# Routed rows scattered in three groups, and the attention's last output product in halves with its scales spread by TensorE

## The chip, the cores and the metric

One core of one Trainium2 chip. The time is device microseconds of one execution of the whole program, read as the median of several runs.

## What is computed

The input X is 4 batches of 512 tokens with 256 features. Two layers follow one another, each normalised ahead and behind and added to its input:

```python
x = x + _layernorm(_L0_attn_ref(_layernorm(x, axis=-1), ...), axis=-1)
x = x + _layernorm(_L0_ffn_ref(_layernorm(x, axis=-1), ...), axis=-1)
```

The first layer is a linear attention. The second is the one that the change touches: causal softmax attention with 32 query heads of 64 features over 8 key/value heads, its output product with `wo`, and then a mixture of 8 experts that takes the best two experts of each token:

```python
attn = jax.nn.softmax(scores, axis=-1)
out = jnp.einsum('bhqk,bhkd->bhqd', attn, v)
return out @ wo
...
h = x + attention(rmsnorm(x, ln1_w), wq, wk, wv, wo)
return h + moe(rmsnorm(h, ln2_w), gate_w, w1, w2, w3)
```

`moe` takes softmax(t @ gate_w), the top two experts of each token with their shares, relu(t @ w1) * (t @ w3), a product with w2, and the sum over the two experts.

## The kernel before

The program has five stages, one behind the other with a barrier between them: `layer_one`, `attention`, `route`, `experts`, `combine`. Only `attention` changes. It runs through 16 **pairs** t = 0 to 15; a pair is two key/value heads of one batch, so b = t // 4 is the batch and k = t % 4 the pair in it. A pair is eight **units** o = 0 to 7: four blocks of 128 queries (u) for each of its two heads (par). The order of every engine inside a unit is a list of words written by hand (`AGENDA`, L812 on), from which each engine takes its own part:

- TensorE: `score` (two matmuls per query head in a part high and a part low, L986 and L987), `turn` (transposes of the probabilities, L1051), `mix` (probabilities times v, L1061), `proj` (projections for what comes next, L973), `rows` (the output product of the pair before, four matmuls per 128 tokens, L995), and `inverse` (a transpose of the reciprocals of the softmax sums, L1085).
- ScalarE: the exponentials (L1138) and most copies out of PSUM. VectorE: the running minimum (L1337), half of the copies, `add_rows` (L1344), which adds an output block to the residual z, the reciprocals (L1503) and their copy to SBUF (L1508), and in batches 1 to 3 the routing of the batch before.
- GpSimd (POOL): everything in its program order. In each pair it splits k, q and the weights of what comes next into a high and a low part (`split_k`, `split_q`, `split_weights`), scales the mixed heads by the reciprocals (`scale`, L1262, one instruction for each par), and issues the indirect DMAs that scatter the routed rows of the batch before into `slot_rows` (`scatter`, L1279). The scores of the next unit 0 wait on TensorE for POOL's `k_split` and `q_split`.
- SyncE (SP): weight loads, and `spread`, which writes the reciprocals from SBUF to DRAM (L888) and reads them back, broadcast over 64 partitions, by four DMAs (L894) into `scales`.

A batch has eight scatters, one for each 128 tokens and each of the two experts. Before, they go in two groups of four: the first in pair k = 3 of the next batch, between `split_weights("wq0")` and `split_k(t, 0)`, the second at the same place in the pair behind it (k = 0). Both groups of batch 2 are issued in the last pair, t = 15. After each group POOL waits for all its DMAs to land:

```python
            def scatter(b, c):
                ...
                for i in range(TS):
                    pool.indirect_dma_start(dram["slot_rows"], ...).then_inc(scattered, 16)
                pool.wait_ge(scattered, 16 * TS * (TOPK * (b - 1) + c + 1))
```

`set_tokens` (L1270) writes the token numbers of the batch into the rows that are scattered; it stands at the start of pair k = 1, behind `free_rows`, which gives the row buffer back.

Behind the last pair there is nothing left to run beside: POOL scales par 0 and par 1 of pair 15 (L1262 twice; par 1 waits for the SP round trip of its reciprocals), TensorE computes the last four output blocks (`rows(ALL, u)`, each of four matmuls over both pars, in the banks of the scores), turns the finished z blocks and multiplies them with the gate weights (`turn_z` L1029, `make_logits` L1038), and VectorE adds the blocks, takes the logits (L1538) and routes batch 3 in a long chain of small instructions. `route` and `experts` start from its result.

Of the kernel before, what the change touches and what calls it, by code (L numbers as in the profile page):

```python
# [8 lines left out]
ALU = mybir.AluOpType  # L9
# [7 lines left out]
P = 128  # L17
# [665 lines left out]
def attention(nc, dram, keep):  # L683
# [9 lines left out]
    with ExitStack() as ctx:  # L693
# [28 lines left out]
        probsT = sb("probsT", [P, 4, GR * P])  # L722
        outT = sb("outT", [P, 2, 2, S])
# [59 lines left out]
        rows_added = sem("rows_added")  # L783
        routing_loaded = sem("routing_loaded")
# [38 lines left out]
        ]  # L823
        PROJECTIONS = ["qa1", "qb1", "k", "qa0", "qb0", "v", "turnv"]
        AHEAD = len(PROJECTIONS) - PROJECTIONS.index("k")
        USES = [tuple(step.split()) for unit in AGENDA for step in unit if step.split()[0] in ("proj", "rows", "inverse", "zturn", "logit", "rank")]
        POOL_STEPS, POOL_STEPS_FIRST = 21, 12
# [25 lines left out]
        def steps(t, o):  # L853

            for what, which in (step.split() for step in AGENDA[o]):
                if skipped(t, (what, which)) or what == "score" and is_last(t) and o == 7:
                    continue
                yield what, int(which) if which.isdigit() else which
# [17 lines left out]
        def _(sp):  # L876
# [20 lines left out]
            def pair(t):  # L897
                if not is_last(t) and not (isinstance(t, int) and t == ALL - 2):
                    for x in ("wkv", "wq0"):
                        at_least(sp, w_split[x], t, 1, 2)  # L900
                        load(x, t + 2)
                spread(t, 0)
                if not is_last(t) and not (isinstance(t, int) and t == ALL - 2):
                    at_least(sp, w_split["wq1"], t, 1, 2)
                    load("wq1", t + 2)
                spread(t, 1)
# [28 lines left out]
        def _(pe):  # L935
            def free_bank(t, use):

                before = [u for u in USES[:USES.index(use)] if not skipped(t, u)]
                if not before:
                    at_least(pe, proj_taken, t, len(PROJECTIONS), AHEAD)  # L940
                    at_least(pe, inverse_taken, t, 2, 0)
                    return
                what, which = before[-1]
                if what == "zturn":
                    pe.wait_ge(zT_taken, 2 * (t // PAIRS - 1) + int(which) + 1)
                elif what == "logit":
                    pe.wait_ge(logits_taken, 2 * (t // PAIRS - 1) + int(which) + 1)
                elif what == "rank":
                    pe.wait_ge(ranks_taken, t // PAIRS)
                elif what == "proj":  # L950
                    at_least(pe, proj_taken, t, len(PROJECTIONS), projected(which) + 1)
                elif what == "rows":
                    at_least(pe, rows_added, t, UNITS, int(which) + 1 - UNITS)
                else:
                    at_least(pe, inverse_taken, t, 2, int(which) + 1)
# [34 lines left out]
            def rows(t, u, bank=PROJ):  # L990
# [3 lines left out]
                for x in range(2 * 2):  # L994
                    last = pe.matmul(ps[:, bank, 0:D], scaledT[:, x // 2, x % 2, u * P:(u + 1) * P],  # L995
                                     wo[:, bass.ds((t - 1) % PAIRS * 4 + x, 1), :].rearrange("p k n -> p (k n)"),
                                     start=(x == 0), stop=(x == 3))
                last.then_inc(rows_in_psum, 1)

# [96 lines left out]
            over_pairs(pe, lambda t, b, k: [unit(t, b, k, o) for o in range(2 * UNITS)])  # L1096
            pe.wait_ge(exp_done, 32 * ALL)
            pe.wait_ge(inverse_taken, 2 * ALL)
            pe.wait_ge(rows_added, (ALL - 1) * UNITS)
            pe.wait_ge(gate_scaled, 2)  # L1100
            rows(ALL, 0, SCORES + 0)
            rows(ALL, 1, SCORES + 1)
            turn_z(0)
            rows(ALL, 2, SCORES + 2)
            turn_z(1)
            make_logits(0)
            rows(ALL, 3, SCORES + 3)
# [91 lines left out]
        def _(pool):  # L1199
            pool.memset(inverse[:], 0.0).then_inc(cleared, 1)  # L1200
            pool.memset(ones[:], 1.0).then_inc(ones_set, 1)
# [71 lines left out]
            def scatter(b, c):  # L1273

                pool.wait_ge(tokens_set, b)
                pool.wait_ge(rows_copied, 2 * b)
                pool.wait_ge(slots_ready, b)
                for i in range(TS):
                    pool.indirect_dma_start(dram["slot_rows"], bass.IndirectOffsetOnAxis(slots[:, c, i:i + 1], 0),  # L1279
                                            t_rows[:, i, c, :], None).then_inc(scattered, 16)  # L1280
                pool.wait_ge(scattered, 16 * TS * (TOPK * (b - 1) + c + 1))
# [6 lines left out]
            def pair(t, b, k):  # L1288
                if routes(b) and k == 1:
                    if b > 1:  # L1290
                        free_rows(b - 1)
                    set_tokens(b)
# [5 lines left out]
                if not is_last(t):  # L1298
                    split_weights("wkv", t, 10)
                    split_weights("wq0", t, 11)  # L1300
                    if routes(b) and k == 3:
                        scatter(b, 0)
                    if k == 0 and b > 1:
                        scatter(b - 1, 1)
# [4 lines left out]
                else:  # L1309
                    scatter(b, 0)  # L1310
                    scatter(b, 1)
# [9 lines left out]
            scale(ALL - 1, 1)  # L1321
# [4 lines left out]
        def _(dve):  # L1326
# [202 lines left out]

            for h in range(GR):  # L1530
                largest(0, 0, h)
            over_pairs(dve, pair)
            for u in range(UNITS):
# [586 lines left out]
```

## Time and profile before

| | |
|---|---|
| median of 3 runs | 1405.38 us (1404.77 to 1405.68) |
| profiled execution, its own time | 1407.04 us |
| its span | 1405.2 us |
| mean granted TensorE clock, of full speed | 0.961 |
| TensorE busy in the span | 1265.5 us, 90% |
| VectorE, ScalarE, POOL busy | 863.1, 841.8, 696.3 us |

The profile's times count from the start of the span. The attention runs from about 109 us to 928 us, the routing of what is left to about 947 us, the experts from there on. The profiled execution took 1.84 us more than its span, and 1.66 us more than the median of the runs.

### The profile page before, as it was taken

Reading aid. Unit: us, or ns where it says so; the run is one execution under the profiler, and the core shown is the slowest. Engines: PE = TensorE matmul, PEld = TensorE weight load, DVE = VectorE, ACT = ScalarE, POOL = GpSimd, SP = SyncE. Lnnn points to the kernel's source line nnn. Section 1 sums busy time; section 2 is a strip of 40 time slices with the busy share of each in tenths; the row PEclk is TensorE's granted clock in tenths of the full one; section 3 lists DMA queues with packets and bytes.
Section 4 is the critical chain, followed back from the end, with each engine's and each line's share of the span. In section 5 each row is a group of like instructions: output and inputs, shape, how many; then the busy total and the mean of one; then the engine's idle time right before and its main releaser. Section 6 shows DMA issues by size and latency. Waiting matters only on the chain. (4 is left out here: it accounts for less than half of the span.)

```text
span 1405.2 us, 26302 instructions
## 1 busy us (share of the span) xinstructions
PE 1265.5 (90%) x8588; PEld 1047.0 (75%) x8588; DVE 863.1 (61%) x2347; ACT 841.8 (60%) x2157; POOL 696.3 (50%) x710
## 2 busy tenths in 40 slices
PE   6965999999999999999998999718999999999990
PEld 3643777777777777777776777518999999999990
DVE  4672555555567655577554586347777777777753
ACT  4563666666665665656665666316666666677653
POOL 4626777767766686776777667221222211212210
PEclk9987999999999999999999999958999999999995
DMA  9933111111111202111111110146766666666624
GB/s 271 270 94 115 33 52 32 46 42 44 39 54 35 66 24 61 39 46 47 47 54 39 42 44 21 56 136 218 210 209 206 207 203 200 201 201 202 208 46 127
DMA packets 131874, 150.52 MB, mean 107 GB/s; under 512 B 8256, under 2 KB 118208, under 8 KB 131776
## 3 DMA queue, kind: packets, MB, share of 16 engines
q1 hardware_dynamic: 123616, 139.05, 32.1%
q0 software_dynamic: 8160, 10.26, 4.2%
q8 instruction: 49, 0.80, 0.2%
q14 instruction: 49, 0.40, 0.1%
HBM read 117.14 MB, written 32.15 MB: 106 GB/s over the span
## 5 line engine op out<-in xcount | busy, mean ns | idle before, releaser
L1138 ACT ACTIVATE probs<-ps,shift 128x256 f32<-128x256 f32 (+3 forms) x512 | 267.0, 528 | 166.1 <-DVE shift L1337 160.5
L1337 DVE CUSTOM_DVE_ANT_0 ps<-ps,causal 128x256 f32<-128x256 f32 (+3 forms) x512 | 244.0, 511 | 192.0 <-PE ps L987 183.3
L1756 PE MATMUL ps<-rowsT_high,w_high 128*128 128x256 f32 x736 | 211.1, 287 | 2.3 <-DVE rowsT_low L1891 1.8
L1864 POOL DMA_INDIRECT sum_rows<-result,token x46 | 71.9, 1563 | 282.4 <-ACT result L1821 275.4
L1756 PE MATMUL ps<-rowsT_high,w_low 128*128 128x256 f32 x736 | 208.2, 283 | 0.0
L1756 PE MATMUL ps<-rowsT_low,w_high 128*128 128x256 f32 x736 | 208.0, 283 | 0.0
L986 PE MATMUL ps<-k_high,q_parts 128*128 128x256 f32 (+3 forms) x512 | 182.7, 370 | 13.4 <-issue 9.9
L1884 DVE TENSOR_TENSOR w_low<-w_raw,w_high 128x512 fp32r<-128x512 f32 x276 | 180.7, 684 | 14.0 <-ACT w_high L1799 14.0
L1051 PE MATMUL ps<-ident,probs 128*128 128x128 f32 x1280 | 183.1, 277 | 3.3 <-DVE probsT L1492 2.5
L1799 ACT CAST w_high<-w_raw 128x512 fp32r<-128x512 f32 x276 | 160.3, 616 | 25.2 <-PEq L1547 23.1
L1061 PE MATMUL ps<-probsT,v 128*64 128x256 f32 x1280 | 167.7, 390 | 2.6 <-DVE probsT L1492 2.2
L1051 PEld LDWEIGHTS ps<-ident,probs 128*128 128x128 f32 x1280 | 143.9, 141 | 32.7 <-issue 18.8
L987 PE MATMUL ps<-k_low,q_parts 128*128 128x256 f32 (+3 forms) x512 | 158.7, 323 | 0.0
L1756 PEld LDWEIGHTS ps<-rowsT_high,w_high 128*128 128x128 f32 x736 | 139.1, 189 | 2.9 <-DVE rowsT_low L1891 2.2
L1756 PEld LDWEIGHTS ps<-rowsT_high,w_low 128*128 128x128 f32 x736 | 140.0, 190 | 0.0
L1756 PEld LDWEIGHTS ps<-rowsT_low,w_high 128*128 128x128 f32 x736 | 139.9, 190 | 0.0
L1492 DVE COPY probsT<-ps 128x512 f32<-128x512 f32 x160 | 110.0, 687 | 47.8 <-PE ps L1051 47.4
L1061 PEld LDWEIGHTS ps<-probsT,v 128*64 128x64 f32 x1280 | 79.7, 136 | 75.7 <-issue 32.4
L995 PE MATMUL ps<-wo,scaledT 128*128 128x256 f32 x512 | 125.5, 390 | 7.2 <-POOL scaledT L1262 6.5
L986 PEld LDWEIGHTS ps<-k_high,q_parts 128*128 128x128 f32 x512 | 97.3, 190 | 44.4 <-issue 35.3
L1899 DVE TENSOR_TENSOR product<-relu,ps 128x512 f32<-128x512 f32 x92 | 62.6, 681 | 95.5 <-ACT relu L1810 95.5
L995 PEld LDWEIGHTS ps<-wo,scaledT 128*128 128x128 f32 x512 | 98.1, 195 | 22.0 <-issue 7.6
(201 smaller groups left out, 2733.4 us busy)
## 6 DMA issues: line engine op xcount, KB each, us to landing
w_raw<-in_w SPq DMA_DIRECT2D x69, 1024.0 KB, 5.0
slot_rows<-zeros SPq DMA_DIRECT2D x10, 1677.0 KB, 20.5
scales<-row_scales SPq DMA_DIRECT2D x128, 128.0 KB, 3.2
wq_raw<-in_wq SPq DMA_DIRECT2D x32, 256.0 KB, 2.8
rows<-slot_rows SPq DMA_DIRECT2D x23, 258.0 KB, 4.8
wkv_raw<-in_wkv SPq DMA_DIRECT2D x16, 256.0 KB, 2.8
x<-in_x SPq DMA_DIRECT2D x4, 512.0 KB, 6.0
wo<-in_wo SPq DMA_DIRECT2D x1, 2048.0 KB, 11.1
```

The costliest lines, as they stand in the source:

```text
L986: pe.matmul(ps[:, SCORES + h, 0:n], q_parts[:, par, h, at], k_high[:, par, 0:n], start=True, stop=False)
L987: pe.matmul(ps[:, SCORES + h, 0:n], q_parts[:, par, h, at], k_low[:, par, 0:n], start=False, stop=True).then_inc(scores_in_psum, 1)
L995: last = pe.matmul(ps[:, bank, 0:D], scaledT[:, x // 2, x % 2, u * P:(u + 1) * P], wo[:, bass.ds((t - 1) % PAIRS * 4 + x, 1), :].rearrange ...
L1051: last = pe.transpose(ps[:, TURN + n % 2, h * P:(h + 1) * P], probs[:, u % 2, h, j * P:(j + 1) * P], ident[:])
L1061: last = pe.matmul(ps[a * HD:(a + 1) * HD, MIX, 0:2 * P].rearrange("p (m q) -> p m q", q=P), v[:, j, par * HD:(par + 1) * HD], heads[:, a] ...
L1138: act.activation(probs[:, u % 2, h, 0:n], ps[:, SCORES + h, 0:n], ACT.Exp, bias=shift[:, u % 2, h:h + 1], scale=-1.0, accum_out=total[:, p ...
L1337: dve.tensor_tensor_reduce(bank, bank, causal[:, S - n:S], -float(HD) ** -0.5, -NEG, ALU.add, ALU.min, shift[:, u % 2, h:h + 1]).then_inc( ...
L1492: dve.tensor_copy(probsT[:, (n + 2 * par) % 4, :], ps[:, TURN, :]).then_inc(turned_taken[0], 1)
L1756: last = pe.matmul(ps[:, UP + m % 4, at:at + BLK], parts[x][a][:, par, c, m * P:(m + 1) * P], rowsT[b][:, par, c * BLK:(c + 1) * BLK], sta ...
L1799: act.copy(parts[x][0][:, par, i, k], raw[x][:, i, k]).then_inc(high_ready[x], 1)
L1864: pool.indirect_dma_start(dram["sum_rows"], bass.IndirectOffsetOnAxis(token[:, par, h:h + 1], 0), result[:, par, h, :], None, compute_op=A ...
L1884: dve.tensor_tensor(parts[x][1][:, par, i, k], raw[x][:, i, k], parts[x][0][:, par, i, k].bitcast(F32), ALU.subtract)\
```

## The change

It has two parts.

**Scatters.** The eight scatters of a batch go in three groups of 3, 3 and 2 (`GROUPS`), in pair k = 3 and the two pairs behind it (k = 0 and k = 1). In the last pair all three groups of batch 2 follow each other, each with its wait for landing. `set_tokens` stands ahead of the first group, and `free_rows` behind the last.

**The attention's end.** For the last par of the last pair there is no round trip through DRAM and no scale on POOL. A constant `spreader` (16 rows, from the identity, made by POOL at the start of the stage) lets TensorE spread the transposed reciprocals over the partitions into the two `TURN` banks (`spread_inverse`, eight matmuls of 128 columns with 16 rows), and VectorE multiplies `outT` by PSUM in one instruction (`scale_last`). The last output blocks are computed in halves (`half_rows`): par 0 of all four blocks first, each into its own bank, then par 1 of each. In the last unit (`LAST_UNIT`) `rows 3` of the pair before stands first instead of behind `inverse 1`.

```diff
+        spreader = sb("spreader", [UNITS * GR, UNITS * GR, HD])
...
+        LAST_UNIT = ["rows 3", "invert 1", "turn 0", "inverse 1", "mix 0"]
...
-            for what, which in (step.split() for step in AGENDA[o]):
-                if skipped(t, (what, which)) or what == "score" and is_last(t) and o == 7:
+            for what, which in (step.split() for step in (LAST_UNIT if is_last(t) and o == 7 else AGENDA[o])):
+                if skipped(t, (what, which)):
...
-                spread(t, 1)
+                if not is_last(t):
+                    spread(t, 1)
...
+            def half_rows(u, par):
+
+                for m in range(2):
+                    last = pe.matmul(ps[:, SCORES + u, 0:D], scaledT[:, par, m, u * P:(u + 1) * P],
+                                     wo[:, (PAIRS - 1) * 4 + 2 * par + m, :], start=(par + m == 0), stop=(par + m == 2))
+                if par:
+                    last.then_inc(rows_in_psum, 1)
+
+            def spread_inverse():
+
+                pe.wait_ge(spreader_set, 1)
+                pe.wait_ge(inverse_taken, 2 * ALL)
+                pe.wait_ge(turned_taken[0], ALL * TURNS)
+                pe.wait_ge(turned_taken[1], ALL * TURNS)
+                for m in range(2):
+                    for u in range(UNITS):
+                        n = (2 * u + m) * 2
+                        last = pe.matmul(ps[:, TURN + m, u * P:(u + 1) * P], spreader[:, n:n + 2, :].rearrange("k a p -> k (a p)"), inverseT[:],
+                                         start=True, stop=True)
+                last.then_inc(spread_in_psum, 1)
...
+            spread_inverse()
             pe.wait_ge(exp_done, 32 * ALL)
-            pe.wait_ge(inverse_taken, 2 * ALL)
-            pe.wait_ge(rows_added, (ALL - 1) * UNITS)
+            pe.wait_ge(scaled[0], ALL)
+            for u in range(UNITS):
+                half_rows(u, 0)
+            pe.wait_ge(scaled[1], ALL)
             pe.wait_ge(gate_scaled, 2)
-            rows(ALL, 0, SCORES + 0)
-            rows(ALL, 1, SCORES + 1)
+            half_rows(0, 1)
+            half_rows(1, 1)
             turn_z(0)
-            rows(ALL, 2, SCORES + 2)
+            half_rows(2, 1)
             turn_z(1)
             make_logits(0)
-            rows(ALL, 3, SCORES + 3)
+            half_rows(3, 1)
...
+            pool.tensor_copy(spreader[:], ident[0:UNITS * GR, 0:UNITS * GR].unsqueeze(2).to_broadcast([UNITS * GR, UNITS * GR, HD]))\
+                .then_inc(spreader_set, 1)
...
-            def scatter(b, c):
-
-                pool.wait_ge(tokens_set, b)
-                pool.wait_ge(rows_copied, 2 * b)
-                pool.wait_ge(slots_ready, b)
-                for i in range(TS):
+            GROUPS = (0, 3, 6, TS * TOPK)
+
+            def scatter(b, g):
+
+                if g == 0:
+                    pool.wait_ge(tokens_set, b)
+                    pool.wait_ge(rows_copied, 2 * b)
+                    pool.wait_ge(slots_ready, b)
+                for n in range(GROUPS[g], GROUPS[g + 1]):
+                    i, c = n % TS, n // TS
                     pool.indirect_dma_start(dram["slot_rows"], bass.IndirectOffsetOnAxis(slots[:, c, i:i + 1], 0),
                                             t_rows[:, i, c, :], None).then_inc(scattered, 16)
-                pool.wait_ge(scattered, 16 * TS * (TOPK * (b - 1) + c + 1))
+                pool.wait_ge(scattered, 16 * (TS * TOPK * (b - 1) + GROUPS[g + 1]))
...
-                if routes(b) and k == 1:
-                    if b > 1:
-                        free_rows(b - 1)
-                    set_tokens(b)
...
                     if routes(b) and k == 3:
+                        set_tokens(b)
                         scatter(b, 0)
-                    if k == 0 and b > 1:
-                        scatter(b - 1, 1)
+                    if k < 2 and b > 1:
+                        scatter(b - 1, k + 1)
+                    if k == 1 and b > 1:
+                        free_rows(b - 1)
...
                 else:
-                    scatter(b, 0)
-                    scatter(b, 1)
+                    set_tokens(b)
+                    for g in range(3):
+                        scatter(b, g)
                 scale(t, 0)
...
-            scale(ALL - 1, 1)
...
+            def scale_last():
+
+                dve.wait_ge(spread_in_psum, 1)
+                dve.wait_ge(mixed_taken, 8 * ALL)
+                dve.wait_ge(rows_in_psum, (ALL - 1) * UNITS)
+                dve.tensor_tensor(scaledT[:, 1], outT[:, 1], ps[:, TURN:TURN + 2, :], ALU.mult).then_inc(scaled[1], 1)
...
             over_pairs(dve, pair)
+            scale_last()
```

How the instructions move, at three places. POOL in pair 7 (k = 3), from the last weight split to the k split; before:

```order
L1219 CAST wq_high<-wq_raw 128x512 [waits wkv_split,proj_in_psum,wq0_loaded]
L1220 TENSOR_TENSOR wq_low<-wq_raw,wq_high 128x512 [waits pool_step2]
L1279 DMA slot_rows<-t_rows,slots 16640x258 [waits wq0_split,slots_ready,rows_copied,tokens_set]
L1279 DMA slot_rows<-t_rows,slots 16640x258 x3
L1234 CAST k_high<-k_raw 64x512 [waits scattered_early,proj_taken]
```

and now:

```order
L1303 COPY t_rows<-token_ids 128x8 [waits wq0_split,routing_loaded]
L1316 DMA slot_rows<-t_rows,slots 16640x258 [waits rows_copied,slots_ready,tokens_set]
L1316 DMA slot_rows<-t_rows,slots 16640x258 x2
L1267 CAST k_high<-k_raw 64x512 [waits scattered_early,proj_taken]
L1268 CAST k_high<-k_raw 64x512 [waits pool_step2]
```

One scatter has gone out and the small copy has come in; in pair 8 (k = 0) one scatter goes out too and nothing comes in. POOL in pair 9 (k = 1), where nothing stood at this place before, now has:

```order
L1253 TENSOR_TENSOR wq_low<-wq_raw,wq_high 128x512 [waits pool_step2]
L1316 DMA slot_rows<-t_rows,slots 16640x258 [waits wq0_split]
L1316 DMA slot_rows<-t_rows,slots 16640x258
L1267 CAST k_high<-k_raw 64x512 [waits scattered_early,proj_taken]
L1268 CAST k_high<-k_raw 64x512 [waits pool_step2]
```

The two last scatters of the batch stand ahead of the k split there, which waits for their landing. POOL at the end of the last pair, before:

```order
L1279 DMA slot_rows<-t_rows,slots 16640x258 [waits q_split,slots_ready,rows_copied,tokens_set]
L1279 DMA slot_rows<-t_rows,slots 16640x258 x3
L1279 DMA slot_rows<-t_rows,slots 16640x258 [waits rows_copied,slots_ready,tokens_set,scattered_early]
L1279 DMA slot_rows<-t_rows,slots 16640x258 x3
L1262 TENSOR_TENSOR scaledT<-outT,scales 128x1024 [waits rows_in_psum,mixed_taken,scattered_early,scales_loaded0]
L1262 TENSOR_TENSOR scaledT<-outT,scales 128x1024 [waits scaled0,rows_in_psum,scales_loaded1,mixed_taken]
```

and now:

```order
L1303 COPY t_rows<-token_ids 128x8 [waits q_split,routing_loaded]
L1316 DMA slot_rows<-t_rows,slots 16640x258 [waits rows_copied,slots_ready,tokens_set]
L1316 DMA slot_rows<-t_rows,slots 16640x258 x2
L1316 DMA slot_rows<-t_rows,slots 16640x258 [waits scattered_early]
L1316 DMA slot_rows<-t_rows,slots 16640x258 x2
L1316 DMA slot_rows<-t_rows,slots 16640x258 [waits scattered_early]
L1316 DMA slot_rows<-t_rows,slots 16640x258
L1295 TENSOR_TENSOR scaledT<-outT,scales 128x1024 [waits rows_in_psum,mixed_taken,scattered_early,scales_loaded0]
```

There is one landing wait more ahead of the scale of par 0, and the scale of par 1 is gone. TensorE at the attention's end, before:

```order
L1051 MATMUL ps<-ident,probs 128x128 [waits exp_done] x3
L1085 MATMUL ps<-ident,inverse 128x128 [waits inverse_ready,rows_added]
L995 MATMUL ps<-wo,scaledT 128x256 [waits scaled1,scaled0,inverse_taken]
L995 MATMUL ps<-wo,scaledT 128x256 x3
L1061 MATMUL ps<-probsT,v 64x256 [waits mixed_taken,turned_by_act]
L1061 MATMUL ps<-probsT,v 64x256
L995 MATMUL ps<-wo,scaledT 128x256 [waits gate_scaled,scaled0,rows_added,scaled1,inverse_taken,exp_done]
L995 MATMUL ps<-wo,scaledT 128x256 x3
```

and now:

```order
L1002 MATMUL ps<-wo,scaledT 128x256 [waits scaled1,scaled0,rows_added]
L1002 MATMUL ps<-wo,scaledT 128x256 x3
L1079 MATMUL ps<-ident,probs 128x128 [waits exp_done,turned_by_act]
L1079 MATMUL ps<-ident,probs 128x128 [waits exp_done] x3
L1113 MATMUL ps<-ident,inverse 128x128 [waits inverse_ready,rows_added]
L1089 MATMUL ps<-probsT,v 64x256 [waits mixed_taken,turned_by_act]
L1089 MATMUL ps<-probsT,v 64x256
L1024 MATMUL ps<-inverseT,spreader 128x128 [waits turned_by_dve,turned_by_act,inverse_taken,spreader_set]
L1024 MATMUL ps<-inverseT,spreader 128x128 x7
L1010 MATMUL ps<-wo,scaledT 128x256 [waits scaled0,exp_done]
L1010 MATMUL ps<-wo,scaledT 128x256 x7
L1010 MATMUL ps<-wo,scaledT 128x256 [waits gate_scaled,scaled1]
```

The output product of the pair before stands ahead of the last transposes, the spreading matmuls follow the last mix, and the first eight of the last product's sixteen matmuls wait for par 0 alone.

## Rows read from the trace of the kernel before

**Rows 1.** The page: busy time of each engine in the span

```profile
PE 1265.5 (90%) x8588; PEld 1047.0 (75%) x8588; DVE 863.1 (61%) x2347; ACT 841.8 (60%) x2157; POOL 696.3 (50%) x710
```

**Rows 2.** Who waited for whom, TensorE, 160 to 900 us: total us, times, longest

```profile
PE ps L986 <- issue: 9.9, 5, 2.8
```

**Rows 3.** Timeline of TensorE: start us, us, engine line op [idle before <-releaser]

```profile
504.77 0.47 PE L986 MATMUL ps<-k_high,q_parts 128*128 128x512 f32 x1 [1.62 <-issue]
...
553.99 0.47 PE L986 MATMUL ps<-k_high,q_parts 128*128 128x512 f32 x1 [2.82 <-issue]
...
749.59 0.47 PE L986 MATMUL ps<-k_high,q_parts 128*128 128x512 f32 x1 [1.05 <-issue]
...
754.11 0.47 PE L986 MATMUL ps<-k_high,q_parts 128*128 128x512 f32 x1 [2.81 <-issue]
```

**Rows 4.** Timeline of POOL behind the first and last scatter group outside the last pair

```profile
491.26 0.60 POOL L1234 CAST k_high<-k_raw 64x512 fp32r<-64x512 f32 x1 [3.04 <-DMA slot_rows<-t_rows,slots]
...
740.66 0.60 POOL L1234 CAST k_high<-k_raw 64x512 fp32r<-64x512 f32 x1 [4.34 <-DMA slot_rows<-t_rows,slots]
```

**Rows 5.** Timeline of POOL and TensorE in pair 9 (k = 1)

```profile
561.70 0.20 POOL L1270 COPY t_rows<-token_ids 128x8 f32<-128x8 f32 x1 [0.26 <-POOL scaledT L1262]
...
588.63 0.60 POOL L1234 CAST k_high<-k_raw 64x512 fp32r<-64x512 f32 x1 [5.71 <-ACT k_raw L1123]
...
600.75 1.29 POOL L1251 TENSOR_TENSOR q_parts<-q_raw,q_parts 64x512 fp32r<-64x512 f32 x1 [0.18 <-POOL q_parts L1249]
...
605.06 0.39 PE L986 MATMUL ps<-k_high,q_parts 128*128 128x512 f32 x1
```

**Rows 6.** Timeline of TensorE at the attention's end

```profile
894.47 0.66 PE L1051 MATMUL ps<-ident,probs 128*128 128x128 f32 x4
...
895.97 1.99 PE L995 MATMUL ps<-wo,scaledT 128*128 128x256 f32 x8 [0.51 <-DVE inverseT L1508]
897.89 0.65 PE L1061 MATMUL ps<-probsT,v 128*64 128x256 f32 x4
905.05 6.20 PE L995 MATMUL ps<-wo,scaledT 128*128 128x256 f32 x16 [6.51 <-POOL scaledT L1262]
...
911.31 1.89 PE L995 MATMUL ps<-wo,scaledT 128*128 128x256 f32 x8
...
913.62 1.97 PE L995 MATMUL ps<-wo,scaledT 128*128 128x256 f32 x8
```

**Rows 7.** Timeline of POOL in the last pair

```profile
875.38 1.01 POOL L1279 DMA_INDIRECT slot_rows<-t_rows,slots  x1 [0.92 <-POOL q_parts L1251]
...
884.84 0.96 POOL L1279 DMA_INDIRECT slot_rows<-t_rows,slots  x1 [4.64 <-DMA slot_rows<-t_rows,slots]
...
888.63 0.96 POOL L1279 DMA_INDIRECT slot_rows<-t_rows,slots  x1 [0.30 <-issue]
898.26 2.34 POOL L1262 TENSOR_TENSOR scaledT<-outT,scales 128x1024 f32<-128x1024 f32 x1 [8.67 <-PE ps L995]
902.57 2.34 POOL L1262 TENSOR_TENSOR scaledT<-outT,scales 128x1024 f32<-128x1024 f32 x1 [1.97 <-DMA scales<-row_scales]
```

**Rows 8.** Stretches: length; busy PE, PEld, DVE, ACT, POOL; granted clock; DMA share; GB/s

```profile
901.00:905.00 4.00, 0.00 (x0) 0.00 (x0) 0.00 (x0) 0.00 (x0) 2.34 (x1) 0.79 0.11 29
905.00:907.00 2.00, 1.95 (x5) 1.62 (x6) 0.00 (x0) 0.00 (x0) 0.20 (x1) 0.50 0.00 0
...
911.00:913.00 2.00, 2.00 (x12) 1.71 (x11) 0.85 (x2) 0.37 (x1) 0.00 (x0) 1.00 0.00 0
```

**Rows 9.** Timeline of VectorE at the attention's end

```profile
895.63 0.28 DVE L1508 COPY inverseT<-ps 16x128 f32<-16x128 f32 x1 [0.62 <-PE ps L1085]
...
915.63 0.42 DVE L1344 TENSOR_TENSOR z<-z,ps 128x256 f32<-128x256 f32 x1 [1.51 <-PE ps L995]
...
917.73 0.19 DVE L1538 COPY logits<-ps 128x32 f32<-128x32 f32 x1 [1.22 <-PE ps L1038]
```

**Rows 10.** Timeline of POOL at the attention's start

```profile
112.41 0.61 POOL L1219 CAST wkv_high<-wkv_raw 128x512 fp32r<-128x512 f32 x1 [2.63 <-DMA wkv_raw<-in_wkv]
```

More of the change, by code:

```diff
@@ L783, in attention @@
         rows_added = sem("rows_added")
+        spreader_set = sem("spreader_set")
+        spread_in_psum = sem("spread_in_psum")
         routing_loaded = sem("routing_loaded")
@@ L826, in attention @@
         USES = [tuple(step.split()) for unit in AGENDA for step in unit if step.split()[0] in ("proj", "rows", "inverse", "zturn", "logit", "rank")]
+        LAST_USES = [tuple(step.split()) for unit in (*AGENDA[:-1], LAST_UNIT) for step in unit if step.split()[0] in ("proj", "rows", "inverse", "zturn", "logit", "rank")]
         POOL_STEPS, POOL_STEPS_FIRST = 21, 12
@@ L936, in free_bank @@
             def free_bank(t, use):
-                before = [u for u in USES[:USES.index(use)] if not skipped(t, u)]
+                uses = LAST_USES if is_last(t) else USES
+                before = [u for u in uses[:uses.index(use)] if not skipped(t, u)]
                 if not before:
@@ L988, in score, with rows @@
                           start=False, stop=True).then_inc(scores_in_psum, 1)
-            def rows(t, u, bank=PROJ):
+            def rows(t, u):
                 at_least(pe, scaled[0], t, 1, 0)
@@ L994, in rows @@
                 for x in range(2 * 2):
-                    last = pe.matmul(ps[:, bank, 0:D], scaledT[:, x // 2, x % 2, u * P:(u + 1) * P],
+                    last = pe.matmul(ps[:, PROJ, 0:D], scaledT[:, x // 2, x % 2, u * P:(u + 1) * P],
                                      wo[:, bass.ds((t - 1) % PAIRS * 4 + x, 1), :].rearrange("p k n -> p (k n)"),
```

## The prediction

> **What bounds the kernel now.** The page comes first: TensorE is busy 90% of the span, every other engine 61% or less [rows 1]. A gain must therefore come from places where TensorE stands still, or runs slowly. The list of who waited for whom shows how little it stands still inside the attention: over 740 us the only large item is "issue" ahead of the scores, 9.9 us in five waits, the longest 2.8 [rows 2]. The timeline gives their places: 1.62 us in pair 7, 2.82 in pair 8, 1.05 and 2.81 in pair 12 [rows 3], and by the total another 1.6 in pair 11. These are exactly the pairs in which POOL issues four scatters ahead of `split_k`, and TensorE resumes when POOL's second q split is done: in pair 9 that split ends 600.75 + 1.29 = 602.04, 13.4 us behind the k cast at 588.63 [rows 5]; in pair 7 the k cast is at 491.26 [rows 4], plus 13.4 gives 504.67, and TensorE starts at 504.77. So "issue" stands for POOL here. The other place is the attention's end, where nothing runs beside: TensorE waits 6.51 us for POOL's second scale and then needs 6.20 us for two output blocks [rows 6], at a granted clock of 0.50 of 2.4 GHz, which is 1.2 GHz [rows 8].
>
> **Scatters in pairs 7, 8, 11, 12.** One scatter costs POOL (888.63 - 884.84) / 3 = 1.26 us [rows 7]. Pairs 8 and 12 lose one: POOL reaches its k cast 1.26 us earlier, and the stalls there (2.82, and 1.05 + 2.81) are longer than that, so TensorE gets all of it, 2 x 1.26. Pairs 7 and 11 lose one scatter and gain `set_tokens`, which cost 562.09 - 561.70, about 0.4 us, a copy of 0.20 and its waits [rows 5]: 0.86 of stalls of 1.62 each, 2 x 0.86. What POOL waits behind the last scatter (3.04 to 4.34 us [rows 4]) is the way of the last DMA, and I leave it as it is. Sum: 4.2 us. Bounds: nothing, if landing takes 1.3 us longer, as between the ends of rows 4; all 9.9 if it takes that much less in the long stalls. I take 4.2, since nothing changes for the last DMA.
>
> **Scatters in pairs 9 and 13.** Two are new. POOL ended its weight split at 588.63 - 5.71 = 582.92 and waited for k [rows 5]. Now it starts 0.4 earlier (no `set_tokens`), issues after 0.92 [rows 7], is through at 583.45 + 1.26 + 0.97 = 585.7, and waits 3.0 to 4.3 for landing: k cast at 588.7 to 590.0 instead of 588.63. TensorE took the third score at 605.06, 3.0 us behind the end of the q split [rows 5]. A delay of 0.1 to 1.4 lies inside that. Cost nothing; the cover is those 3.0 us, and beyond them each us costs one.
>
> **The attention's end, what is late first.** `rows 3` now stands first in the last unit, where TensorE is free at 894.47 [rows 6]. At 8 records in about 1.9 us it ends at 896.4. Behind it the four turns (0.66), the transpose, and VectorE's 0.42 for the sum [rows 9], ahead of the reciprocal; before, from the start of the turns to the end of VectorE's copy of the transposed reciprocals took 895.91 - 894.47 = 1.44 [rows 6, 9], so now 896.4 + 1.44 plus 0.3 for VectorE's order = 898.2. The last mix (0.65 [rows 6]) fits before that. The spread is 8 matmuls of 128 columns: half the columns of 8 products, which as four products took 1.89 (8 records [rows 6]), so again about 1.9, and it ends at 900.1. The trace has no matmul with 16 rows of weights; bounds are 1.3 (twice the 0.66 of four 128-column transposes [rows 6]) and twice 1.9 at the low clock. I take 1.9.
>
> **POOL in the last pair.** It must still scale par 0. Scatters: first issue at 875.38 + 0.4 = 875.8; three end 2 x 1.26 + 0.96 later, 879.3; landing wait 4.64 to the next issue [rows 7]: 883.9; three end at 887.4; wait again: 892.1; two end at 894.3; then the wait for landing and the hand-over, 3.0 to 4.3 [rows 4]: 897.3 to 898.6, middle 897.9. Before, the same instruction stood waiting for `rows 3` until 898.26 [rows 7], so a third wait in the queue costs nothing against before, but it takes the place of the wait removed: without it POOL could start at 896.7. With 2.34 us and the hand-over of 0.14 (902.57 + 2.34 to 905.05 [rows 6, 7]) the half products begin at 900.4, just behind the spread. VectorE's last scale has 1024 elements; at most four times the 0.42 us that 256 take [rows 9], 1.7 us: 900.2 to 901.9, while par 0 keeps TensorE busy for half of the product, some 3.5 us, until 903.9. It is hidden.
>
> **The end's sum.** TensorE starts the last product at 900.4 instead of 905.05: 4.7 us. The product itself took from 905.05 to 913.62 + 1.81 = 915.4, 10.4 us, the first two blocks at the low clock (6.20 for 16 records, against 1.89 for 8 later [rows 6]). The clock was granted in full still at first and fell during the idle stretch 901 to 905 (0.79 in the mean [rows 8]). Now there is no idle stretch but for a few tenths, so all four blocks run at 2.4 GHz: 4 x 1.75 plus 0.8 for what stands between them = 7.8. That is 2.6 less. What follows the last block (2.1 us from its sum at 915.63 to the logits at 917.73 [rows 9]) and all of the routing, a chain on VectorE, stay as they are, and the experts begin that much earlier. Sum of the end: 7.3 us; bounds 4.7 (clock as before) less 1.3 for POOL's landing, so 3.4, and 7.6 if the spread and not POOL decides.
>
> **Small things.** `spreader` is one POOL copy of 1024 elements; the 1024-element product takes 2.34 [rows 7], and POOL waits 2.63 for a weight load there [rows 10]: nothing. If it took longer, the excess would delay the first projection one for one. SP's five DMAs that go (one store, four loads) had only POOL's second scale waiting for them, counted above.
>
> **Sum.** 4.2 + 7.3 = 11.5 us off the profiled execution: 1407.04 - 11.5 = 1395.5. That execution stood 1.66 above the median of the runs, so for the median 1405.38 - 11.5 = **1393.9 us**.
>
> **A rule of the skill beside this.** The landing waits of 3.0 to 4.6 us are what the groups pay for [rows 4, 7]. The Trainium skill (DMA: Bandwidth & Descriptors, Anatomy of one DMA — SWDGE (gpsimd) path) fits a GpSimd DMA as 2.0 us plus its bytes by 436e3, for one scatter of 132 KB an estimated 2.3 us, nearly all of it completion, which every group that is waited for pays anew; that speaks against a third group. By 2.3 us a wait, POOL would be free before `rows 3` is done and the sum would be 0.3 us larger; the waits of this trace are longer, and the sum goes by them.
>
> **Rivals.** (A) *The clock stays low.* The last product again starts at 1.2 GHz, because something idles after the last exponentials. For it: before, it fell in the idle stretch in front of this product [rows 8]. Against: that stretch is gone. It keeps 4.7 of 7.3: 1396.5. By the Trainium skill (TensorE: Matmul & The Clock Gate, Part 1) the throttled state is the default and activity releases it, which would favour this if the spread's 16-row matmuls count for little; no row has such a matmul. (B) *The middle pays nothing*, as landings take longer, or pairs 9 and 13 give back what the others win: 1405.38 - 7.3 = 1398.1. For it: landing spreads over 1.3 us [rows 4]. Against: it takes over 3.0 us of slack. (C) *POOL's third wait decides.* If each wait of the last pair is 1.3 us longer (the spread of rows 4), POOL is 3.9 late: 1397.8. (D) *The change doesn't do what it says*: with three waits POOL's scale of par 0 ends only when that of par 1 did before (904.9 [rows 7]), the halves all wait for it after an idle stretch as long as before's, and pairs 7 to 12 give under 2 us: 1403.5 to 1405.4, no change. It takes landings 1.5 us longer than in rows 4 and 7. (E) *Slower.* Landing grows by x in every group, since the scatters now meet other weight loads. In pairs 7, 8, 11, 12 it costs x each, in 9 and 13 x less at least 1.6 (3.0 of slack less 1.4), in the last pair 3x: 9x - 3.2. To end over 0.2% slower it must eat 11.5 and 2.8 more: x from 1.9 us. With 2.0 it gives 1408.7. No landing among rows 4 and 7 is over 1.6 us longer than the shortest.
>
> **Chances.** Forecast 0.70; A 0.08, B 0.10, C 0.06, D 0.04, E 0.02. A measurement of this kernel can tell about 0.2% (2.8 us) from no change. Faster by more than that hold the forecast and A to C: 0.94; D is the same: 0.04; E slower: 0.02. The range: below the forecast, more of the 9.9 us may go (3 us); above, A, C and B end at 1398.1, with a few tenths for the measurement. So 1390.9 to 1398.6, which leaves out D, E and mixtures of the others.
>
> **What would show it.** In the new profile: "issue" ahead of the scores near 5.7 us instead of 9.9, none of it in pairs 9 and 13; POOL's k cast in pair 7 about 0.9 us, in pair 8 about 1.3 us closer to ScalarE's k copy; POOL's first scale of pair 15 starting 3 to 4.3 us behind the last scatter, not behind `rows 3`; granted clock 1.00 through the whole last product; the logits copy 11 to 12 us earlier than 917.73; equal lengths from there. Wrong would be: a clock of 0.5 in the last product (A), stalls at the old length (B), the first halves starting later than 901 less what the middle won (C, D).

## The result

The changed kernel takes 1390.84 us in the median of 4 runs (1389.27 to 1392.33), against 1405.53 (4 runs, 1404.77 to 1407.62) for the kernel before. The ratio of the runs is 0.9886, its 95% interval 0.9868 to 0.9904 (the two medians alone give 0.9895, which lies in it). The interval is clear of 1, so the kernel is faster, as forecast, but by 14.7 us where 11.5 were forecast, and the median lies just below the range's lower end of 1390.9. The profiled execution took 1391.16 us, its span 1389.3.

Where did the 15.9 us between the two spans go? POOL scales a par once in each half pair, so the starts of that instruction are milestones that stand in both traces. Par 1 of pair 14 starts at 858.70 instead of 867.55: 8.85 us came out of the middle, where 4.2 were forecast. From there to VectorE's copy of the logits it takes 901.46 - 858.70 = 42.76 instead of 917.73 - 867.55 = 50.18: 7.42 at the end, where 7.3 were forecast. From the logits to the end of the span 487.8 us pass, against 487.5.

### The middle

TensorE's waits ahead of the scores, in the list of who waited for whom (160 to 900 us), answer to [rows 2]:

```profile
PE ps L993 <- issue: 3.1, 4, 1.4
```

They are 3.1 us and not the 5.7 that the forecast left. POOL's k casts in pairs 7, 8, 11 and 12 show why, in its timeline of the changed kernel; they answer to [rows 4]:

```profile
490.90 0.60 POOL L1267 CAST k_high<-k_raw 64x512 fp32r<-64x512 f32 x1 [3.76 <-DMA slot_rows<-t_rows,slots]
...
537.84 0.60 POOL L1267 CAST k_high<-k_raw 64x512 fp32r<-64x512 f32 x1 [2.31 <-DMA slot_rows<-t_rows,slots]
...
685.20 0.60 POOL L1267 CAST k_high<-k_raw 64x512 fp32r<-64x512 f32 x1 [3.98 <-DMA slot_rows<-t_rows,slots]
...
731.75 0.60 POOL L1267 CAST k_high<-k_raw 64x512 fp32r<-64x512 f32 x1 [1.92 <-DMA slot_rows<-t_rows,slots]
```

The wait in brackets is the landing of the last scatter. In pairs 8 and 12 (second and fourth row) it is 2.31 and 1.92 us; before it was 3.32 and 4.34. There POOL gained the scatter and 1.0 and 2.4 us more. In pairs 7 and 11 it grew, from 3.04 and 3.62 to 3.76 and 3.98, and ate 0.72 and 0.36 of the 0.86 that the fewer scatters gave in each.

The other piece is in a row of the kernel before that the prediction did not look at. This is TensorE's timeline of the kernel before in pair 8, behind the wait of 2.82 us of [rows 3]:

```profile
555.00 3.46 PE L995 MATMUL ps<-wo,scaledT 128*128 128x256 f32 x8
```

and this its stretches (columns as in [rows 8]), the last three numbers being the granted clock, the DMA share and GB/s:

```profile
554.00:556.00 2.00, 2.00 (x7) 1.65 (x8) 1.11 (x3) 0.32 (x1) 1.64 (x2) 0.79 0.00 0
556.00:558.00 2.00, 2.00 (x6) 1.39 (x5) 0.29 (x2) 1.13 (x4) 0.25 (x1) 0.50 0.17 48
```

The clock was granted at 0.50, 1.2 GHz, and the product took 3.46 us. (The profile shows two records for each of these matmuls, so 8 records are four matmuls.) In the changed kernel, behind a wait of 0.56, the same product runs at full clock:

```profile
551.37 0.47 PE L993 MATMUL ps<-k_high,q_parts 128*128 128x512 f32 x1 [0.56 <-issue]
...
552.37 1.89 PE L1002 MATMUL ps<-wo,scaledT 128*128 128x256 f32 x8
```

That is 1.57 us that no list of idle time shows. Sum of the middle: 9.9 - 3.1 = 6.8 of waits and 1.6 of clock are 8.4 of the 8.85; the other 0.4 us are not placed. In pair 9 POOL waits for k as before, only shorter (5.71 in [rows 5]); the two new scatters are hidden:

```profile
584.40 0.61 POOL L1267 CAST k_high<-k_raw 64x512 fp32r<-64x512 f32 x1 [3.21 <-ACT k_raw L1154]
```

### The end

TensorE's timeline of the changed kernel, against [rows 6]:

```profile
885.60 1.99 PE L1002 MATMUL ps<-wo,scaledT 128*128 128x256 f32 x8
887.43 0.60 PE L1079 MATMUL ps<-ident,probs 128*128 128x128 f32 x4
888.36 0.30 PE L1113 MATMUL ps<-ident,inverse 128*128 128x128 f32 x1 [0.33 <-DVE inverse L1539]
888.71 0.65 PE L1089 MATMUL ps<-probsT,v 128*64 128x256 f32 x4
889.29 2.05 PE L1024 MATMUL ps<-inverseT,spreader 16*128 16x128 f32 x16
891.26 5.45 PE L1010 MATMUL ps<-wo,scaledT 128*128 128x256 f32 x24
```

`rows 3`, the turns, the transposed reciprocals, the last mix, the spread, and then without a gap the first 24 records of the last product, which are par 0 of four blocks and par 1 of two. Nothing idles for more than 0.33 us. The clock stays up (stretches as in [rows 8]):

```profile
891.00:893.00 2.00, 2.00 (x11) 1.70 (x11) 1.22 (x1) 0.00 (x0) 0.00 (x0) 1.00 0.00 0
893.00:895.00 2.00, 2.00 (x11) 1.77 (x10) 0.00 (x0) 0.00 (x0) 0.00 (x0) 1.00 0.00 0
```

POOL, against [rows 7], and VectorE, against [rows 9]:

```profile
873.97 0.96 POOL L1316 DMA_INDIRECT slot_rows<-t_rows,slots  x1 [3.35 <-DMA slot_rows<-t_rows,slots]
...
879.39 0.96 POOL L1316 DMA_INDIRECT slot_rows<-t_rows,slots  x1 [1.93 <-DMA slot_rows<-t_rows,slots]
...
887.89 2.34 POOL L1295 TENSOR_TENSOR scaledT<-outT,scales 128x1024 f32<-128x1024 f32 x1 [6.28 <-PE ps L1002]
```

```profile
891.37 1.22 DVE L1571 TENSOR_TENSOR scaledT<-outT,ps 128x1024 f32<-128x1024 f32 x1 [2.25 <-PE ps L1024]
...
901.46 0.19 DVE L1582 COPY logits<-ps 128x32 f32<-128x32 f32 x1 [1.21 <-PE ps L1066]
```

The third landing wait was not on the path: with landings of 3.35 and 1.93 instead of 4.64, POOL stood waiting 6.28 us for `rows 3`. The spread decided the start of the last product, at 891.26, and POOL's scale was over at 890.23. VectorE's scale took 1.22 us beside par 0. At the start of the attention the copy that makes `spreader` takes 1.03 us and lies in POOL's wait for its first weights:

```profile
109.66 1.03 POOL L1232 COPY spreader<-ident 16x1024 f32<-16x1024 f32 x1
```

### The profile page after: what moved, and what is told of

It reads as the page before. It is cut to its first block and busy times, and to the rows that moved or that the text cites. A ratio compares the mean times of both kernels' runs of the same rounds, so it can differ in the third digit from the quotient of the medians.

```text
span 1389.3 us, 26324 instructions
## 1 busy us (share of the span) xinstructions
PE 1263.1 (91%) x8604; PEld 1046.4 (75%) x8604; DVE 863.4 (62%) x2348; ACT 841.9 (61%) x2157; POOL 695.9 (50%) x710
## 5 line engine op out<-in xcount | busy, mean ns | idle before, releaser
L1002 PE MATMUL ps<-wo,scaledT 128*128 128x256 f32 x480 | 113.9, 380 | 0.1
L1816 PE MATMUL ps<-w_high,gatedT_high 128*128 128x256 f32 x368 | 105.0, 285 | 3.3 <-DVE gatedT_low L1949 1.2
```

The source lines that it names most:

```text
L1002: last = pe.matmul(ps[:, PROJ, 0:D], scaledT[:, x // 2, x % 2, u * P:(u + 1) * P], wo[:, bass.ds((t - 1) % PAIRS * 4 + x, 1), :].rearrange ...
L1816: last = pe.matmul(ps[:, DOWN + h, 0:D], gatedT[a][:, m, h * P:(h + 1) * P], parts["w2"][b][:, par, m, :], start=((m, a, b) == (0, 0, 0)), ...
```

## The experiments

Medians of the kernel before moved between the sets of runs: 1407.68, 1408.33 and 1406.67 beside the three sets below, 1405.53 above. So ratios are compared within a set, and positions inside a trace where they are finer. "Middle" is the stretch from POOL's first scale of the attention (174.31 in the trace of before) to par 1 of pair 14, 693.2 us before and 684.4 in the changed kernel. "End" is from there to the logits.

### The two halves of the change alone (first set)

**Scatters only.** The kernel before with the new `scatter`, `pair` and `GROUPS`:

```diff
+            GROUPS = (0, 3, 6, TS * TOPK)
...
                     if routes(b) and k == 3:
+                        set_tokens(b)
                         scatter(b, 0)
-                    if k == 0 and b > 1:
-                        scatter(b - 1, 1)
+                    if k < 2 and b > 1:
+                        scatter(b - 1, k + 1)
```

> Only the scatter part of the change (groups of 3, 3 and 2, set_tokens moved), the attention's end as before. Theory 1 (the middle of the attention gave twice what was predicted, because the long stalls of pairs 8 and 12 went nearly whole and pair 8 kept its clock): about 8.7 us less than before, 1396.8, with pair 8's product (8 records of L995) at 1.9 us instead of 3.46. Rival (the middle gave the predicted 4.2 and the excess came at the end): 1401.3.

1397.18 us (6 runs), ratio 0.9925 (0.9906 to 0.9944). Middle 683.5: 9.7 us less than before. End 49.7, against 50.2 before. Pair 8's product is fast again:

```profile
551.44 1.89 PE L995 MATMUL ps<-wo,scaledT 128*128 128x256 f32 x8
```

Theory 1 holds, the rival (1401.3) doesn't: the excess came in the middle.

**The end only.** The changed kernel with `scatter` and `pair` of before:

```diff
-            GROUPS = (0, 3, 6, TS * TOPK)
+            def scatter(b, c):
...
-                    if k < 2 and b > 1:
-                        scatter(b - 1, k + 1)
+                    if k == 0 and b > 1:
+                        scatter(b - 1, 1)
```

> Only the rewritten end, the scatters in two groups of four as before. Theory 1: the end gives the predicted 7.3 to 7.5 us, 1398.1, the stalls of pairs 7, 8, 11 and 12 stand as before (near 9.9 us), and pair 8's product is slow again wherever its stall is near 2.8 us. Rival: the end gives 10 us or more, 1395 or less.

1401.59 us (11 runs), ratio 0.9957 (0.9943 to 0.9971): 6.1 us less than the set's before. Its end takes 42.75, 7.43 less than before. Its middle takes 692.8, and the traces show two slow products instead of one, in TensorE's timeline:

```profile
552.40 0.47 PE L993 MATMUL ps<-k_high,q_parts 128*128 128x512 f32 x1 [1.90 <-issue]
553.41 3.55 PE L1002 MATMUL ps<-wo,scaledT 128*128 128x256 f32 x8
...
702.38 0.47 PE L993 MATMUL ps<-k_high,q_parts 128*128 128x512 f32 x1 [1.94 <-issue]
...
703.37 3.33 PE L1002 MATMUL ps<-wo,scaledT 128*128 128x256 f32 x8
...
753.00 0.47 PE L993 MATMUL ps<-k_high,q_parts 128*128 128x512 f32 x1 [2.75 <-issue]
```

The waits of 1.90 and 1.94 are followed by a slow product; the longer one of 2.75 is not: the product behind it takes 1.89 us. The two halves give 10.5 and 6.1 us of medians, together 16.6, and the whole gives 16.1 in the same set: they add up.

**The changed kernel again**, beside them and once more in the third set.

> The changed kernel once more, for a second trace of its landings. Theory 1 (the landing wait behind a group varies from execution to execution): the four waits ahead of the k cast, which were 3.76, 2.31, 3.98 and 1.92 us, come out otherwise by up to 1 us, the time within 2 us of 1390.8. Rival (second groups land sooner by their place or rows): again near 2 us in pairs 8 and 12 and near 4 in pairs 7 and 11.

> The changed kernel for the comparison with groups of 2, 3 and 3. Theory 1: 1390 to 1392; its two long landings in pairs 7 and 11 again (3.2 to 4.4 us) and short ones in 8 and 12 (1.9 to 2.6), so that the gain in the middle is again 7.5 to 9 us. Rival: landings of 3 to 4.3 in pairs 8 and 12 as before the change, and a middle of 4 to 6.

1391.56 us, ratio 0.988 (0.9857 to 0.9903), and 1390.23, ratio 0.9883 (0.9866 to 0.9899). The middle is 8.2 and 8.8 us shorter than before, and the landings keep their pattern: 4.09, 2.41, 4.32, 1.98 and 3.32, 2.68, 3.71, 2.49 in pairs 7, 8, 11, 12. That they vary by up to 1 us is true, but in pairs 8 and 12 they are shorter than in pairs 7 and 11 each time, as the rival said.

### How many scatters in which pair

**Groups of 2, 3, 3**, twice; **groups of 3, 4, 1**; and the **experts swapped**:

```diff
-            GROUPS = (0, 3, 6, TS * TOPK)
+            GROUPS = (0, 2, 5, TS * TOPK)
```

```diff
-            GROUPS = (0, 3, 6, TS * TOPK)
+            GROUPS = (0, 3, 7, TS * TOPK)
```

```diff
-                    i, c = n % TS, n // TS
+                    i, c = n % TS, 1 - n // TS
```

> The changed kernel with groups of 3, 4 and 1: four scatters again in pairs 8 and 12, three still in 7 and 11. Theory 1 (number of scatters ahead of the k cast): waits of TensorE in pairs 8 and 12 come back by 1.3 us each and by what the landing wait grows (from about 2.3 to 2.3 to 4.3), 2.5 to 6.5 us slower than the changed kernel, and where a wait passes about 2 us the product behind it may run at half clock, 1.6 us more. Rival (the tokens' copy and the split of the waits, not the number, made the gain): same as the changed kernel.

1398.70 us (4 runs), ratio 0.9935 (0.992 to 0.995). The changed kernel was not in this set; by the ratios the difference is 0.9935 - 0.9886 = 0.0049, about 7 us. Its middle is 0.5 us less than before's: one scatter moved from pairs 9 and 13 into 8 and 12 undoes nearly all of the middle's gain, with landings of 2.75 and 3.70 us in pairs 8 and 12. TensorE in both pairs:

```profile
552.75 0.47 PE L993 MATMUL ps<-k_high,q_parts 128*128 128x512 f32 x1 [2.24 <-issue]
...
553.81 3.50 PE L1002 MATMUL ps<-wo,scaledT 128*128 128x256 f32 x8
...
751.40 0.56 PE L993 MATMUL ps<-k_high,q_parts 128*128 128x512 f32 x1 [2.81 <-issue]
...
753.04 2.88 PE L1002 MATMUL ps<-wo,scaledT 128*128 128x256 f32 x8
```

> The changed kernel with the rows of the second experts scattered first, groups of 3, 3 and 2 unchanged. Theory 1 (the landing wait goes with the place in the order, pairs 7 and 11 long, pairs 8 and 12 short, since the first DMAs behind a long pause land late): again 3.2 to 4.3 us in pairs 7 and 11 and 1.9 to 2.4 in pairs 8 and 12. Rival (it goes with the rows that are written): the short and the long waits change places or mix.

One run, 1392.71 us. The landings are 3.77, 2.53, 3.96, 2.55: the same pattern with other rows. It goes with the place, not with the rows. That a long pause ahead of the scatters is the reason, as the expectation has it, was not tried.

> The changed kernel with groups of 2, 3 and 3: one scatter less in pairs 7 and 11, one more in pairs 9 and 13. Theory 1 (POOL's lateness is what TensorE waits for, and pairs 9 and 13 have slack): the waits of 1.4 and 1.0 us in pairs 7 and 11 shrink to nearly nothing, nothing new in 9 and 13, about 2.2 us less than the changed kernel. Rival (pairs 9 and 13 have no more room): the same time or more, with new waits there.

> Groups of 2, 3 and 3 once more beside the changed kernel on the same chip. Theory 1: 1 to 2 us less than the changed kernel, as both profiles said (1387.3 against 1389.3 and 1391.1 of span). Rival: no difference that shows in the medians.

1390.85 us beside 1391.56 for the changed kernel, and 1389.63 beside 1390.23: 0.7 and 0.6 us less, which the intervals don't tell from nothing (ratios 0.9878, 0.9855 to 0.99, and 0.988, 0.9863 to 0.9896). Its traces have middles of 10.7 and 11.2 us less than before, about 2 less than the changed kernel's, with waits of 1.3 and 0.9 us left, none in pairs 9 and 13; but the medians bear out only a part of it.

### Work in the wait

**`rows 3` ahead of `score 2`** in the last unit of every pair, on the kernel before and on top of groups of 2, 3, 3:

```diff
-... "inverse 1", "score 1", "score 2", "score 3", "rows 3", "mix 0", "proj turnv"],
+... "inverse 1", "score 1", "rows 3", "score 2", "score 3", "mix 0", "proj turnv"],
```

> The kernel before with one thing else: in the last unit of each pair the output product rows 3 stands ahead of score 2 instead of behind score 3, so that TensorE has 1.9 us of work while it waits for POOL's second q split. Theory 1 (the long stalls cost their length, and where they lower the clock 1.6 us more): the waits in pairs 7, 8, 11 and 12 shrink by up to 1.9 us each, to 2 to 3 us in all instead of 9.9, no product of a pair at the low clock, 7 to 9 us less than before. Rival (TensorE's wait is only moved, to VectorE's or POOL's next step): within 2 us of before.

1403.10 us (5 runs), ratio 0.9966 (0.9952 to 0.9979), 5.2 us less than the set's before, less than the 7 to 9 expected. The waits go as expected, from 9.9 to 0.6 us, and no product of a pair is slow. But the order costs about 0.3 us in each pair that had nothing to wait for: at par 1 of pair 6, ahead of the first wait, its milestone is 2.0 us further from the first than before's. At par 1 of pair 14 it is 5.6 us nearer to the first, so between the two it gains 7.6.

> Groups of 2, 3 and 3 and the same move of rows 3 on top of the changed kernel. Theory 1: what is left of the waits (1.3 us with 2, 3, 3 alone) goes, 3 to 4 us less than the changed kernel. Rival (the order of the agenda costs something in the twelve other pairs): no better than groups of 2, 3, 3 alone.

1392.38 us (4 runs), ratio 0.989 (0.9875 to 0.9905): no better than the changed kernel. The rival holds: the 1 us of waits that is left costs less than the order. Its landings in pairs 8 and 12 are 3.29 and 3.27 us, behind three scatters as in the changed kernel: with the other order they are not short.

### The parts of the end

**Whole products** behind both scales, and **`rows 3` late**:

```diff
             pe.wait_ge(scaled[0], ALL)
-            for u in range(UNITS):
-                half_rows(u, 0)
             pe.wait_ge(scaled[1], ALL)
             pe.wait_ge(gate_scaled, 2)
+            half_rows(0, 0)
             half_rows(0, 1)
...
```

```diff
-        LAST_UNIT = ["rows 3", "invert 1", "turn 0", "inverse 1", "mix 0"]
+        LAST_UNIT = ["invert 1", "turn 0", "inverse 1", "rows 3", "mix 0"]
```

> The changed kernel with the last output product whole again: TensorE waits for both scales and then computes par 0 and par 1 of each block together; the spread and VectorE's scale stay. Theory 1 (the end's gain is the start 4.7 us earlier plus the clock, and halves only hide VectorE's 1.2 us): the product starts 1.3 to 2.5 us later, still at full clock, 1 to 2.5 us slower than the changed kernel. Rival (the halves are the point): 4 us or more slower, as TensorE's clock falls in the wait.

Median 1394.70; one of its four runs took 2556.73, the others 1391.53 to 1395.64; ratio without that one 0.9917 (0.9898 to 0.9937), against 0.9883 for the changed kernel in this set. Its end takes 45.99 us. TensorE waits 1.52 us for VectorE and then needs 5.38 us for 16 records, at the low clock in part:

```profile
887.13 2.05 PE L1024 MATMUL ps<-inverseT,spreader 16*128 16x128 f32 x16
890.70 5.38 PE L1010 MATMUL ps<-wo,scaledT 128*128 128x256 f32 x16 [1.52 <-DVE scaledT L1573]
```

That is 3.2 us more than the changed kernel's 42.76, but the clock was low at the end in the changed kernel's trace of this set too, with no such wait (44.45, shown below). Against that trace the end is 1.5 us longer, as theory 1 has it, and the medians of the runs, 1393.76 without the long one against 1390.23, say 3.5. The rival's 4 us or more is in neither.

> The changed kernel with rows 3 of the last unit behind inverse 1 again. Theory 1 (POOL's scale of par 0 waits for rows 3 and its 2.3 us are now on the path): POOL's scale starts about 1.5 us later and so do the halves, but the spread comes earlier and fills; 0.5 to 1.5 us slower. Rival (the spread decides): the same or faster, since the reciprocals come 1.9 us earlier.

1391.16 us (4 runs), ratio 0.9896 (0.988 to 0.9913), against 0.9883 for the changed kernel in this set: not told apart. Its end takes 45.02. Against the trace of the changed kernel from the same set, which also had the low clock at the end (44.45), that is 0.6 us more, and the halves wait 0.22 us for POOL's scale, as theory 1 has it.

That trace, of the second repetition, shows the low clock with no idle stretch ahead of it:

```profile
888.66 2.05 PE L1024 MATMUL ps<-inverseT,spreader 16*128 16x128 f32 x16
890.64 7.13 PE L1010 MATMUL ps<-wo,scaledT 128*128 128x256 f32 x24
```

```profile
890.00:892.00 2.00, 2.00 (x11) 1.68 (x10) 1.22 (x1) 0.00 (x0) 0.07 (x1) 0.76 0.00 0
892.00:894.00 2.00, 2.00 (x6) 1.56 (x6) 0.00 (x0) 0.00 (x0) 0.00 (x0) 0.50 0.00 0
```

24 records take 7.13 us instead of 5.45.

**Not tried.** Taking the landing waits away altogether, which would show their part by itself, and the end with the scale on VectorE but the reciprocals still by way of DRAM.

## Why the prediction missed

**What bounds the kernel**: right. TensorE's waits ahead of the scores follow POOL's second q split, and everything taken from POOL there comes back on TensorE (scatters only, groups of 3, 4, 1). What was read too little is the row behind the wait: in pair 8 the wait also lowered the clock, and the product after it took 1.57 us more. The prediction looked for a low clock only at the attention's end. That is the first step that failed, "TensorE gets all of it, 2 x 1.26": the wait's price is its length and, in some executions, the slow product behind it. Pairs 8 and 12, forecast at 2.5 us, gave 2.26 and 3.71 us of waits and 1.57 of clock, 7.5 in all.

**Landing behind the last scatter**, "I leave it as it is": this is the second step, and the larger one. In pairs 8 and 12 it went from 3.32 and 4.34 to 2.31 and 1.92. Half of that is luck of the one profiled execution: over all traces with four scatters in those pairs (before, end only, 3-4-1, `rows 3` moved on the kernel before) the wait is 2.33 to 4.34, in the mean of the eight 3.2; over the seven traces with groups of 3, 3, 2 and the order of before (changed kernel three times, scatters only, experts swapped, whole products, `rows 3` late) it is 1.92 to 2.68, mean 2.4. So a group of three lands 0.8 us sooner there than one of four. Nearly all of that is pair 12 (3.11 to 4.34 against 1.92 to 2.55); in pair 8 the two overlap (2.33 to 3.32 against 2.25 to 2.68). And it does not hold with `rows 3` moved: there four scatters waited 2.46 and 3.11 us and three, in groups of 2, 3, 3, waited 3.29 and 3.27. The bound of "all 9.9" had covered this, but the range gave only 3 us to it. Why three land sooner was not settled; that it isn't the rows that are written was shown (experts swapped).

**Pairs 7 and 11**: the term of 2 x 0.86 came out as 0.24 and 0.64 of shorter waits in this execution, because the landings there grew; scatters alone had 0.46 and 0.41 us of wait left, with landings of 3.18 and 3.45. **Pairs 9 and 13**: nothing, as forecast.

**The end**: 7.3 forecast, 7.42 in this trace, and 7.43 with the end alone. Its steps: start of `rows 3`, spread of 1.9 (1.97 measured from start to start), VectorE's scale hidden (1.22), full clock, the product 8.1 us long where 7.8 were forecast. The full clock was in part luck, as the next paragraph shows. Wrong in it was what decides the start: not POOL's third landing wait but the spread; the two were forecast 0.3 us apart, so the sum didn't feel it. The start of the last product is 891.26, which with the 8.85 us that the middle won is 900.1 of before's clock time, against 900.4 forecast.

**Rivals.** A (the clock stays low) describes some executions and not others: of the nine traces whose end is the changed kernel's, seven take 42.75 to 42.78 us and two, the second repetition and the second trace of groups of 2, 3, 3, both of the third set, take 44.45 and 44.44, which is 1.7 us more. B, C, D and E did not occur. The rule of the Trainium skill (DMA: Bandwidth & Descriptors, Anatomy of one DMA — SWDGE (gpsimd) path), by which one scatter of 132 KB is an estimated 2.3 us, is nearer to the landings of pairs 8 and 12 with three scatters (1.92 to 2.68) than to those of pairs 7 and 11 (2.83 to 4.32).

**The size.** By its terms: middle 8.85 against 4.2, end 7.42 against 7.3. The medians give 14.7, the profiled executions 15.9; the profiled execution of before was 1.5 us above its median and that of after 0.3. In the two sets that repeat the changed kernel, its median is 16.1 and 16.4 us below before's.

## What to carry to other kernels

Behind a wait of the engine that bounds the kernel, read the next instructions too: their duration against the same instruction elsewhere, and the granted clock there, tell whether the wait cost more than its length. Where work can be handed out in groups to an engine that others wait for, put the smallest group where the slack is smallest (here the traces say so, by about 2 us, while the medians of 2, 3, 3 and 3, 3, 2 are not told apart), and price a wait for DMA landings by its spread over all rows, not by the row in front of you. Filling a wait by changing the order everywhere costs in all the places that had no wait; here it gave back at least a quarter of what it won (2.0 of 7.6 us).

## What the hardware showed

In pairs 7 to 12, over all traces of these kernels, TensorE's clock fell behind waits of 2.82, 1.90, 1.94, 2.24 and 2.81 us, but not behind another of 2.81 and one of 2.75. Each fall made a product of 8 records last 2.88 to 3.55 us instead of 1.89. So a wait of the same length costs that length in one place and 1.0 to 1.7 us more in another. Whether kernels with short waits also spread less is not shown: in the first set four runs of the changed kernel span 1.8 us, sixteen of the kernel before 8.5 and eleven of the end only 6.6, but six of scatters only span 4.1, and in the second four of groups of 3, 4, 1, with long waits, 1.5.

At the end the clock also fell with TensorE busy (24 records in 7.13 us against 5.45), in some executions and not in others, directly behind the turns, the last mix and the spread with its 16 rows of weights. All four traces of the third set had it, whole products and `rows 3` late among them, and of the traces with the new end none of the first two sets. The three sets ran on three chips, so the chip may be the reason; what decides it was not tried and stays open. The Trainium skill (TensorE: Matmul & The Clock Gate, Why this matters for your kernels) names idle gaps between matmuls as what lowers the clock. In the trace of the second repetition it was lowered with no gap over 0.4 us in the 20 us ahead of it, so a stream without long gaps is no guarantee.
